# Ring buffers for gathered rows in the attention stage, and layer two's own product of the source rows formed in the last dense stage of a four-layer graph network

## The diff under test

In stage C the single buffers for gathered rows become rings: `pu` has two buffers and `pv` three, each with a semaphore of its own. ScalarE's copy of `pv` into `pv_kept` goes; VectorE reads the ring's buffer itself. The gather of source rows of iteration i now waits for the values of iteration i-2 (before: i-1), and that of target rows for the end of iteration i-3. The places of the steps in stage C are new for all engines.

In stage B the S rows' own product of layer two is neither formed, evicted nor stored; the scale and shift of that normalisation are kept in SBUF (`scale2`, `shift2`). Stage E no longer loads it: a third unit normalises the S rows of x2 with the kept factors, transposes them and multiplies them by `W_self2`, and VectorE adds the neighbours' part from PSUM in two halves. Stage E's period goes from 4 to 6 steps.

```diff
@@ -56,6 +56,10 @@
+    def rows(self, i):
+
+        return self.x[i % len(self.x)] if isinstance(self.x, list) else self.x
+
@@ -133,7 +137,11 @@
     x2t = {s: dram(f"x2_{s}", [E, C]) for s in "DS"}
-    self2 = {s: dram(f"self2_{s}", [E, C]) for s in "DS"}
+    self2 = {"D": dram("self2_D", [E, C])}
+
+    def second_norm(i):
+
+        return scale2[:, i * J:(i + 1) * J], shift2[:, i * J:(i + 1) * J]
     fwd2 = dram("fwd2", [2 * E, C])
@@ -228,6 +236,7 @@
     pads = keep("pads", [P, 2])
+    scale2, shift2 = keep("scale2", [P, T]), keep("shift2", [P, T])
     scale0, shift0 = keep("scale0", [P, NB * J]), keep("shift0", [P, NB * J])
@@ -451,7 +460,7 @@
         def stats(self, v, i, k):
-            st, sm, x, n = self.st[k % NST], self.sm[k % NST], self.u[k].x, self.plan.n
+            st, sm, x, n = self.st[k % NST], self.sm[k % NST], self.u[k].rows(i), self.plan.n
             full = self.plan.full(n)
@@ -506,7 +515,7 @@
             for j in range(J):
-                ins = AC.activation(h[:, j, 0:C], self.u[k].x[:, j, :], ACT.Relu, scale=scale[:, j:j + 1],
+                ins = AC.activation(h[:, j, 0:C], self.u[k].rows(i)[:, j, :], ACT.Relu, scale=scale[:, j:j + 1],
                                     bias=shift[:, j:j + 1])
@@ -1268,20 +1277,20 @@
         x2s = tile("x2s", [P, J, C])
-        part2 = [tile(f"part2{n}", [P, J, C]) for n in range(3)]
+        part2 = [tile(f"part2{n}", [P, J, C]) for n in range(2)]
         s_in = {k: sem("loaded_" + k) for k in "DS"}
...
         s_rst, s_xst = sem("stored_res"), sem("stored_x2")
-        s_2st = [sem(f"stored_part2{n}") for n in range(3)]
+        s_2st = [sem(f"stored_part2{n}") for n in range(2)]
         s_map, s_lmap = dma_sem(ctx, "B_source_named"), dma_sem(ctx, "B_lead_named")
...
                   ready=lambda v, i: v.wait_ge(s_x1["S"], START + i + 1))
-        uT = Unit("S2", x2s, [("self2", None, "A"), ("fwd2", None, "A"), ("bwd2", None, "A")],
+        uT = Unit("S2", x2s, [("fwd2", None, "A"), ("bwd2", None, "A")], kept=second_norm,
                   ready=lambda v, i: v.wait_ge(st.s_done["D"], i * pl.by["D"] + pl.taken("D", kS, 1, 1)))
@@ -1333,7 +1342,7 @@
             def store_parts(sp, i):
-                for q, to in enumerate((own(self2["S"], i), rows(fwd2, i, E), rows(bwd2, i, E))):
+                for q, to in enumerate((rows(fwd2, i, E), rows(bwd2, i, E))):
                     wait_sp(sp, st.s_done["A"], i * pl.by["A"] + pl.taken("A", kT, 1, q))
@@ -1384,7 +1393,7 @@
                 for half in range(2):
-                    for q in range(3):
+                    for q in range(2):
                         if half == 0:
@@ -1408,8 +1417,7 @@
         s_x0, s_fin = sem("x_block"), sem("out_stored")
-        pu, pv = tile("pu", [P, J, C]), tile("pv", [P, J, C])
-        pv_kept = tile("pv_kept", [P, 2 * J, C])
+        pu, pv = ([tile(f"{n}{k}", [P, J, C]) for k in range(r)] for n, r in (("pu", 2), ("pv", 3)))
         z, zs, zf, mixed = (tile(n, [P, J, C]) for n in ("z", "zs", "zf", "mixed"))
@@ -1430,9 +1438,10 @@
         s_con, s_con2, s_set = sem("att_loaded"), sem("eb_loaded"), sem("constants_set")
-        s_pu, s_pv, s_slots = (dma_sem(ctx, "C_" + n) for n in ("src_rows", "dst_rows", "slots_fetched"))
+        s_slots = dma_sem(ctx, "C_slots_fetched")
+        s_pu, s_pv = ([dma_sem(ctx, f"C_{n}{k}") for k in range(r)] for n, r in (("src_rows", 2), ("dst_rows", 3)))
         s_dr, s_rl = sem("equalities_loaded"), sem("res_loaded")
-        s_lg, s_ls, s_kept = sem("logits_ready"), sem("self_logits_ready"), sem("pv_kept")
+        s_lg, s_ls = sem("logits_ready"), sem("self_logits_ready")
         s_lT, s_lgT, s_G, s_R = sem("logits_turned"), sem("logits_row_ready"), sem("maximum_ready"), sem("maximum_turned")
@@ -1450,20 +1459,16 @@
-        def kept_rows(i):
-
-            return pv_kept[:, bass.ds((i % 2) * J, J), :]
-
         @block.gpsimd
...
-                if i > 0:
-                    wait_sw(pool, s_kept, START + i)
+                if i >= 3:
+                    wait_sw(pool, s_x2, START + i - 2)
                 for j in range(J):
-                    gather(pv[:, j, :], proj1[:, :], column(slot_d, i, j)).then_inc(s_pv, 16)
+                    gather(pv[i % 3][:, j, :], proj1[:, :], column(slot_d, i, j)).then_inc(s_pv[i % 3], 16)
@@ -1476,12 +1481,12 @@
                     wait_sw(pool, s_slots, FIRST + EIT * (16 * J))
-                if i > 0:
-                    wait_sw(pool, s_V, START + i)
+                if i >= 2:
+                    wait_sw(pool, s_V, START + i - 1)
                 for j in range(J):
-                    gather(pu[:, j, :], proj1[:, :], column(slot_s, i, j)).then_inc(s_pu, 16)
+                    gather(pu[i % 2][:, j, :], proj1[:, :], column(slot_s, i, j)).then_inc(s_pu[i % 2], 16)
             pipeline(pool, 1, [target_rows, find_slots, source_rows],
-                     places=(1.5, 0.83, 2.17))
+                     places=(1.17, 0.5, 1.83))
@@ -1506,7 +1511,7 @@
                                                     store_parts, runs.move_carry],
-                     places=(1.19, 2.06, 0.69, 0.31, 0.81, 1.56, 2.44, 0.94))
+                     places=(2.06, 2.94, 1.31, 0.44, 1.19, 2.69, 3.56, 1.81))
             for s_ in (s_fin, s_xst, *s_2st):
@@ -1529,8 +1534,8 @@
                 v.wait_ge(s_ls, START + i + 1)
-                v.wait_ge(s_pu, FIRST + i * (16 * J) + 16 * J)
-                step(DV.tensor_tensor(z[:, :, :], pu[:, :, :], kept_rows(i), ALU.add))
+                v.wait_ge(s_pu[i % 2], FIRST + (i // 2 + 1) * (16 * J))
+                step(DV.tensor_tensor(z[:, :, :], pu[i % 2][:, :, :], pv[i % 3][:, :, :], ALU.add))
                 step(DV.scalar_tensor_tensor(out=z[:, :, :], in0=z[:, :, :], scalar=SLOPE, in1=z[:, :, :],
@@ -1540,10 +1545,10 @@
                 step = ch["self"].start(v, i)
-                v.wait_ge(s_kept, START + i + 1)
+                v.wait_ge(s_pv[i % 3], FIRST + (i // 3 + 1) * (16 * J))
                 v.wait_ge(s_arg, START + i)
-                step(DV.scalar_tensor_tensor(out=zs[:, :, :], in0=kept_rows(i), scalar=SLOPE, in1=kept_rows(i),
+                step(DV.scalar_tensor_tensor(out=zs[:, :, :], in0=pv[i % 3][:, :, :], scalar=SLOPE, in1=pv[i % 3][:, :, :],
                                              op0=ALU.mult, op1=ALU.max))
@@ -1575,7 +1580,7 @@
                 v.wait_ge(s_ex, START + i + 1)
-                DV.tensor_tensor(heads(V[:, :, 0:C]), heads(pu[:, :, :]), spread(part(ex, 0)), ALU.mult)
+                DV.tensor_tensor(heads(V[:, :, 0:C]), heads(pu[i % 2][:, :, :]), spread(part(ex, 0)), ALU.mult)
                 DV.tensor_copy(V[:, :, C:CH], part(ex, 0))
@@ -1596,7 +1601,7 @@
                 DV.tensor_tensor(heads(mixed[:, :, :]), heads(runs.total[:, :, 0:C]), spread(gd[:, :, :]), ALU.mult)
-                step(DV.tensor_tensor(heads(zf[:, :, :]), heads(kept_rows(i)), spread(ed[:, :, :]), ALU.mult))
+                step(DV.tensor_tensor(heads(zf[:, :, :]), heads(pv[i % 3][:, :, :]), spread(ed[:, :, :]), ALU.mult))
                 v.wait_ge(s_rl, START + i * 32 + 32)
@@ -1606,16 +1611,11 @@
                         values, finish],
-                     places=(1.25, 1.14, 1.81, 1.36, 1.19, 1.92, 1.53, 1.42, 2.03, 2.31, 1.86, 1.69, 0.08,
-                             0.47, 0.64, 0.75, 0.97, 1.58))
+                     places=(1.42, 1.25, 1.86, 1.64, 1.53, 2.08, 1.69, 1.58, 2.14, 2.47, 2.03, 1.92, 0.31,
+                             0.75, 0.97, 1.19, 1.36, 1.81))
...
         def _(a):
-            def keep_pv(a, i):
-                a.wait_ge(s_pv, FIRST + i * (16 * J) + 16 * J)
-                a.wait_ge(s_x2, i + (START - 1))
-                AC.activation(kept_rows(i), pv[:, :, :], ACT.Copy).then_inc(s_kept, 1)
-
             def logit_rows(n):
@@ -1638,11 +1638,11 @@
             pipeline(a, st.period, st.scalar()
-                     + [second, logit_rows(0), logit_rows(1), keep_pv, exponentials,
+                     + [second, logit_rows(0), logit_rows(1), exponentials,
                         runs.keep_carry, keep_first,
                         runs.keep_sums(1), runs.keep_sums(2)],
-                     places=(2.46, 2.11, 1.93, 2.59, 2.2, 2.07, 2.76, 2.54, 2.28, 2.89, 2.63, 2.98, 2.8, 2.67,
-                             3.33, 1.37, 1.41, 0.5, 1.72, 1.85, 2.02, 2.15, 2.24))
+                     places=(1.7, 1.39, 1.25, 1.89, 1.75, 1.48, 2.07, 1.8, 1.52, 2.16, 1.98, 2.3, 2.11, 2.02,
+                             2.61, 0.84, 0.93, 1.2, 1.34, 1.43, 1.57, 1.66))
@@ -1670,7 +1670,7 @@
                         runs.sums(1), runs.sums(2)],
-                     places=(1.62, 1.32, 1.85, 1.68, 1.91, 1.74, 2.21, 2.03, 2.44, 2.09, 0.5, 0.56, 0.79, 0.97,
+                     places=(1.56, 1.21, 1.74, 1.44, 1.79, 1.68, 2.03, 1.91, 2.32, 1.97, 0.5, 0.62, 0.85, 1.09,
                              1.15, 1.26, 1.38))
@@ -1910,7 +1910,7 @@
```

(37 more changed lines are left out.)

## The program it belongs to

```python
edge_index = jnp.stack([src, dst])
h = jnp.maximum(_layernorm(x), 0.0)
x = x + L0(h, edge_attr_128, ...)      # gated sum over edges, batch norm
h = jnp.maximum(_layernorm(x), 0.0)
x = x + L1(h, edge_attr_2, ...)        # attention over edges and self loops
h = jnp.maximum(_layernorm(x), 0.0)
x = x + L2(h, ...)                     # mean of neighbours, both ways
h = jnp.maximum(_layernorm(x), 0.0)
x = x + L3(h, ...)                     # mean over incoming edges

def L1(x):
    proj = (x @ W_lin.T).reshape(N, H, C)             # H = 4 heads of 32
    ps, pd = proj[src], proj[dst]                     # loops included
    z = leaky_relu(ps + pd, 0.2)
    logits = einsum('ehc,hc->eh', z, att) + reduced[:, None] * W_eb[:, 0]
    e = exp(logits - segment_max(logits, dst)[dst])
    attn = e / segment_sum(e, dst)[dst]
    return segment_sum(attn[:, :, None] * ps, dst) + x @ W_res.T + bias

def L2(feat):
    h = concatenate((feat, mean_aggregate(feat, src, dst), mean_aggregate(feat, dst, src)), axis=1)
    return relu(h @ W.T)                              # W is 128 x 384
```

## The kernel as it stood

| what | value |
|---|---|
| time, median of 3 runs | 5819.66 us (5803.45 to 5851.82) |
| the profiled execution's own time | 5825.88 us |
| its span in the profile | 5824.2 us, mean granted TensorE clock 0.829 |
| busy, share of the span: PE / DVE / ACT / POOL | 71% / 68% / 64% / 57% |
| DMA, mean over the span | 142 GB/s |

### Profiler output for the unedited kernel

One profiled execution on the slowest core, in us unless ns is written; L12 is line 12 of the kernel. 1 busy time (PEld: TensorE's weight loads), 2 busy tenths in 40 slices (PEclk: granted clock), 3 DMA queues, 4 the chain that ended last, 5 costly groups with the idle time before them and its releaser, 6 DMA issues. The chain is left out here.

```text
span 5824.2 us, 89306 instructions
## 1 busy us (share of the span) xinstructions
PE 4144.5 (71%) x25979; PEld 3386.6 (58%) x25979; DVE 3981.1 (68%) x12438; ACT 3754.8 (64%) x9030; POOL 3324.5 (57%) x2432
## 2 busy tenths in 40 slices
PE   2777777678888883777777768888888677743332
PEld 2666656567767672666666657776667566632221
DVE  5888888677777773888888867777777677731111
ACT  2777777679888883667667668888888655520000
POOL 4666666122247715777777715656565445558887
PEclk9888888789998996787888879999999877765555
DMA  5777777246568763444444435555555599943332
GB/s 129 211 200 211 206 206 199 78 125 170 160 166 158 162 162 80 102 122 111 108 113 113 121 97 119 128 127 122 118 124 139 119 250 243 244 118 81 80 81 73
DMA packets 710696, 826.75 MB, mean 142 GB/s; under 512 B 215187, under 2 KB 551261, under 8 KB 710212
## 3 DMA queue, kind: packets, MB, share of 16 engines
q1 hardware_dynamic: 478706, 707.58, 44.8%
q0 software_dynamic: 231008, 113.34, 11.3%
q10 hardware_dynamic: 498, 0.11, 0.0%
HBM read 450.88 MB, written 371.83 MB: 141 GB/s over the span
## 5 line engine op out<-in xcount | busy, mean ns | idle before, releaser
L1741 POOL DMA_INDIRECT back_sums<-D_bs,D_idx x200 | 414.7, 2074 | 208.7 <-issue 99.7
L711 POOL DMA_INDIRECT slot_of<-slot_v,once_i x200 | 257.4, 1287 | 424.1 <-DMA slot_of<-slot_v,once_i 363.1
L509 ACT ACTIVATE D_h<-xl,D_off,D_sm 125x128 f32<-125x128 f32 x1200 | 476.8, 482 | 13.5 <-DVE D_off L491 11.8
L711 POOL DMA_INDIRECT out<-E_x4S,E_outs x200 | 287.8, 1439 | 252.7 <-DVE E_x4S L2002 154.7
L706 POOL DMA_INDIRECT D_fu<-fwd,slot_s x200 | 260.3, 1301 | 279.7 <-PE D_T L837 208.4
L803 PE MATMUL F_carry<-F_pu,run_ends 125*9 125x129 f32 x400 | 88.8, 415 | 390.6 <-DMA F_pu<-proj,slot_s 390.6
L2076 DVE TENSOR_SCALAR F_rc<-F_run_total 125x8 f32<-125x8 f32 x25 | 5.8, 233 | 512.9 <-ACT F_run_total L846 512.9
L706 POOL DMA_INDIRECT slot_s<-slot_of,src_i x200 | 320.6, 1603 | 61.9 <-issue 60.7
L509 ACT ACTIVATE A_h<-A_xg,shift,scale 125x128 f32<-125x128 f32 x800 | 318.1, 482 | 58.0 <-PE A_gram L521 34.1
L706 POOL DMA_INDIRECT C_pu<-proj,slot_s x200 | 250.7, 1254 | 178.7 <-DVE C_run_kept L1585 124.7
L706 POOL DMA_INDIRECT A_xv<-x,dst_i x200 | 243.8, 1219 | 167.2 <-issue 163.0
(11 more groups left out here) (436 smaller groups left out, 14439.5 us busy)
## 6 DMA issues: line engine op xcount, KB each, us to landing
A_xg<-x SPq DMA_DIRECT2D x100, 448.0 KB
back_sums<-A_zero SPq DMA_DIRECT2D x50, 451.5 KB
D_x<-x SPq DMA_DIRECT2D x50, 448.0 KB
out<-D_final SPq DMA_DIRECT2D x50, 448.0 KB
A_drow<-dst_row SPq DMA_DIRECT2D x25, 492.2 KB
A_srow<-src_row SPq DMA_DIRECT2D x25, 488.3 KB
D_srow<-src_row SPq DMA_DIRECT2D x25, 488.3 KB
E_backD<-back_sums SPq DMA_DIRECT2D x25, 451.5 KB
```

The costliest lines, as they stand in the source:

```text
L509: ins = AC.activation(h[:, j, 0:C], self.u[k].x[:, j, :], ACT.Relu, scale=scale[:, j:j + 1], bias=shift[:, j:j + 1])
L711: return GP.indirect_dma_start(out=table, out_offset=bass.IndirectOffsetOnAxis(ap=index, axis=0), in_=of, in_offset=None, bounds_check=lim ...
L1741: GP.indirect_dma_start(out=back[:, :], in_=bs[:, n, :], in_offset=None, compute_op=ALU.add, out_offset=bass.IndirectOffsetOnAxis(ap=colum ...
```

## Timing with the edit

The kernel now needs 4.5% more time.

The changed kernel took 6085.43 us (median of 4 runs, 6081.56 to 6094.13), the kernel before 5820.65 us: a ratio of 1.045, 95% interval 1.0413 to 1.0487. The change cost 265 us.

What follows compares the result with a forecast made beforehand. It took GpSimd's loop, with VectorE close behind, to bound stage C, ScalarE and TensorE stage B, DMA queues stage E. Terms of -62, -35 and -20 us summed to -117 us: 5703 us, predicted 5705, range 5620 to 5785.

Steps and rivals of the forecast that it cites:

- Fewer products and stores in stage B, -35 us: Stage B: one product fewer on TensorE and two evictions fewer on ScalarE save 1.4 us an iteration, -35 us.
- the rings take the wait for the values away, 45.5 to 43 us: Stage C: without GpSimd's 4.8 us wait for the previous iteration's values, an iteration falls from 45.5 to 43 us, -62 us.
- TensorE's work rises to 19.8 us and only 0.8 us are kept: Stage E: one block fewer saves 2 us of DMA, but TensorE's added work leaves 0.8 us an iteration, -20 us.
- The way to the other side: Stage E bound by low-clock TensorE, 22.5 us, +52 us; stage C: VectorE's new order cancels GpSimd's gain; total about 5840 us.

## Afterwards

### Why the prediction was wrong

The main cause: the change moved work well and ordered it badly. Each engine takes its steps in a fixed order, and the change gave new orders to two stages. They cost 217 us in the last dense stage (E) and 137 us in the attention stage (C), as the runs that put back only the order of one of them show (5868.85 and 5948.56 us, against 6085.43 us). With both orders of the kernel before, and all of the change's moved work and rings kept, the kernel took 5690.88 us, 2.2% under the kernel before (ratio 0.9775, 0.9748 to 0.9803). The prediction had counted the work and the buffers and taken the orders for neutral; its 5705 us is close to what the change gives without its orders. By stage that kernel gained 37 us in B, 81 in C and 21 in E (25 times the difference of the iterations), where 35, 62 and 20 were forecast. In the changed kernel as it was given, stage C missed its forecast by 147 us (+85 instead of -62) and stage E by 227 us (+207 instead of -20), which is nearly all of the 380 us between forecast and result.

Step by step, with the time of an iteration and what VectorE waits for in it (its work is the same to 0.7 us in each stage, so the difference is in the waits; this locates the time, the runs show the cause):

| kernel | C: iteration, waits | E: iteration, waits |
|---|---|---|
| before | 45.5, 6.4 us | 20.5, 4.0 us |
| changed | 48.9, 9.4 us | 28.8, 11.7 us |
| changed, order of before in C | 42.1, 3.0 us | 28.9 us |
| changed, order of before in E | 49.2 us | 19.6, 3.2 us |
| before, evictions of D's product moved ahead in E | 45.0 us | 29.4, 12.4 us |

- **Fewer products and stores in stage B, -35 us: right.** The iteration went from 40.2 to 38.9 us, -32 us.
- **Stage C, "the rings take the wait for the values away, 45.5 to 43 us": the mechanism was right, the step to the time failed.** GpSimd's wait of 4.8 us an iteration for the values did vanish, and with the places of before the iteration was 42.1 us, just GpSimd's gathers (34.8 us) and their issue (7.2 us), with VectorE at work for 39.1 us of it, where the prediction had reckoned that 39 us of its work would take 43 to 44. But with the new places of the change it was 48.9 us. The prediction took GpSimd's loop, freed of its wait, as the limit, with VectorE at a share of work taken from another stage. It looked at how much each engine has to do, not at what stands next to what: in the changed kernel VectorE evicts into the final rows straight after the attention's last sums and waits 4.2 us an iteration for TensorE there, 2.0 us for the summed rows, and more in three other places, 9.4 us in all.
- **Stage E, "TensorE's work rises to 19.8 us and only 0.8 us are kept": the work was sized rightly, the time was not.** TensorE was busy 350.35 of 519 us, so 19.4 us an iteration, but the iteration was 28.8 us. The step that failed is that the fullest resource sets the iteration. VectorE's list now puts the evictions of the target rows' product behind their factors with only the two evictions of the source rows' product between, and the start of the source rows behind them all. Between factors and evictions lie the normalisation on ScalarE, the transposes and the products, and VectorE waits for them 7.8 us an iteration; the source rows, which ScalarE and TensorE would need next, come only then. The kernel before has the start, the statistics and the factors of the source rows in that gap. That this order does it is shown from two sides. With nothing but these two evictions of VectorE moved, in the kernel before, which has none of the change, the iteration was 29.4 us and the kernel took 6047.5 us. With the order taken out of the changed kernel and all added work kept (the own product now first on all engines, loads and stores at their steps of before), they were 19.6 us and 5868.85 us. The DMA share, 0.96 in this stage before (4700 to 5110 us), was then 0.90, and the iteration 0.9 us shorter than before, close to the 0.8 us forecast. That the block no longer loaded gives this is argued; no run separates it.
- **The way to the other side** was named in part: a chain too long per block in stage E, and VectorE's order giving back in stage C what GpSimd loses. For stage E it was put down to TensorE at its low clock and priced at 22.5 us an iteration; it was the order, and 28.8 us. For stage C it was priced at no gain; it was a loss of 85 us.
- **TensorE's clock** went with the pauses. In stage C the granted clock was 0.75 against 0.82, the median of a transpose 415 ns against 270 ns, and TensorE's work in an iteration 38.2 us (572.7 / 734 x 48.9) against 34.0 us (611.4 / 818 x 45.5), for the same instructions; with the order of before it was back at 0.84 and 33.9 us. In stage E it was 0.80 before, 0.76 after, 0.88 with the order put right, and 0.67 in the kernel before with the evictions moved. The Trainium skill (TensorE: Matmul & The Clock Gate, Part 1) says that the clock is set by how busy the engine has been recently; the traces agree. Slower matmuls can lengthen the waits in turn. How much of the loss in stage C is this echo, and how much the order by itself, stays open.

Also open is which engine's order in stage C does it. GpSimd's and SyncE's do not by themselves: with theirs alone put back the kernel took 6079.94 us and the iteration 48.8 us. And it isn't the one way from the logits to the maxima: five places moved to shorten it from 16.0 to 11.6 us left the kernel at 6088.95 us. The wait ahead of the final rows was gone, but the waits reappeared ahead of other instructions, 9.9 us in all. And with both orders put back the kernel was 41 us faster than the two losses add up to; some 18 us of that lie in stage D, which no edit touches, at a granted clock of 0.97 against 0.94 and 0.95.

Why did stage E get this order at all? The products of a stage are counted in the order of its units, and VectorE must take them in it: with the own product of the source rows between the target rows (D) and the source rows (S), D's evictions have to come before the start of the source rows, which takes that product. Made the first unit, the own product leaves the evictions of the target rows' product (D) free to stay behind the work of the source rows (S), and since its factors are known, it waits for no statistics.

### What to carry to other kernels

Where engines take their steps in a fixed order, write down each one's list for an iteration before and after a change, and ask of each step that takes another engine's result what own work stands between the request and the taking. A sum of work per engine gives only a floor: here one pair of evictions moved ahead of 7 us of independent work took an iteration of the last dense stage from 20.5 to 29.4 us, with every engine less busy than before. When a change both moves work and reorders, run it once with the old order; a good idea can hide in a slow kernel. And a work item with no dependence on the present statistics belongs first in the counting order, not in the middle.

### What the runs showed of the hardware

In a strict order one early step stops all that stands behind it: ahead of VectorE's two evictions of 0.69 us, taken before the work on the source rows, the changed kernel waited 7.8 us an iteration in the last dense stage, although that work stood next in its list and then waited for almost nothing (1.0 us in 500 us). The Trainium skill (PSUM — Partial Sum Buffer, Engine vs sequencer instructions) calls the queues of ScalarE, VectorE and GpSimd "strict FIFO"; the traces agree.

With a lower share of pauses TensorE was granted a higher clock, and more work cost it little time. With the change and the old order in the last dense stage (E) it did half as much again in transposes and a quarter more in products, busy for 16.7 us an iteration (340.11 / 400 x 19.6, so 15% pauses) at a granted clock of 0.88, against 15.6 us (312.74 / 410 x 20.5, so 24% pauses) at 0.80 before.
